# Expert down product as three fp32r products, with W_down's rows gathered per tile

## The diff under test

W_down is no longer loaded with the other weights. For each tile GpSimd gathers the 128 rows (4 KB each) of the tile's expert from HBM, three tiles ahead into four buffers that lie where W_down lay. ScalarE copies them to a rounded high part, VectorE subtracts for the low part; the same is done with the turned `hid`. The down product then has twelve fp32r matmuls from fixed addresses instead of four f32 ones from a register's offset. On VectorE the copy of y(t-1) stands ahead of the low part of W_down(t). The row numbers for the gather are worked out by two small operations after the routing plan. In the last layer (quantized linear) seven counting semaphores become one, with the same order.

```diff
     def fetch(self, sp, w, e):
...
-        sp.do.dma_start(w[:, begin:down], self.lo_out[:, 2 * e * W_GATE:2 * (e + 1) * W_GATE]).then_inc(*self.s.e_in.at(e, "lo"))
-        sp.do.dma_start(w[:, down:end], self.experts[e][:, 2 * W_GATE:]).then_inc(*self.s.e_in.at(e, "others"))
+        begin = e * W_EXPERT
+        sp.do.dma_start(w[:, begin:begin + 2 * W_GATE], self.lo_out[:, 2 * e * W_GATE:2 * (e + 1) * W_GATE]).then_inc(*self.s.e_in.at(e))
...
-        def down(t, base):
+        def down(t):
             bank, emptied = banks.take(("y", t), s.y, t)
-            pe.wait_ge(s.hidT, t)
+            pe.wait_ge(s.hidT, t, "hid")
+            pe.wait_ge(s.down_lo, "hid", t)
             if emptied:
                 pe.wait_ge(*emptied)
-            for k in range(KH):
-                ins = pe.do.matmul(bank[:, 0:D], self.hidT[t % 2][:, k, :], self.w[:, bass.ds(base + (2 * W_GATE + k * D), D)],
-                                   start=k == 0, stop=k == KH - 1)
-            ins.then_inc(*s.y_ps.at(t))
+            split_product(pe, bank[:, 0:D], lambda k: self.hidT[t % 2].pair(lambda a: a[:, k, :]),
+                          lambda k: self.w_split[t % 2].pair(lambda a: a[:, k * D:(k + 1) * D]), KH).then_inc(*s.y_ps.at(t))
...
             if t + 1 < N_TILES:
                 keep_x(t + 1)
-            act.wait_ge(s.hid_turned, t)
+            act.wait_ge(s.w_fetched[t % 4], t)
             if t >= 2:
                 act.wait_ge(s.y_ps, t - 2)
-            act.do.activation(self.hidT[t % 2][:, :, :], banks["hid", t][:, :].rearrange("p (k q) -> p k q", q=P), ACT.Copy).then_inc(
-                *s.hidT.at(t))
+            act.do.activation(self.w_split[t % 2].hi, self.w_raw[t % 4], ACT.Copy).then_inc(*s.hidT.at(t, "w"))
+            act.wait_ge(s.hid_turned, t)
+            act.do.activation(self.hidT[t % 2].hi[:, :, :], banks["hid", t][:, :].rearrange("p (k q) -> p k q", q=P), ACT.Copy).then_inc(
+                *s.hidT.at(t, "hid"))
...
+        def hidT_lo(t):
+            dve.wait_ge(s.hidT, t, "hid")
+            dve.do.tensor_tensor(self.hidT[t % 2].lo[:, :, :], banks["hid", t][:, :].rearrange("p (k q) -> p k q", q=P),
+                                 self.hidT[t % 2].hi[:, :, :].bitcast(F32), ALU.subtract).then_inc(*s.down_lo.at("hid", t))
+
+        def w_lo(t):
+            dve.wait_ge(s.hidT, t, "w")
+            dve.do.tensor_tensor(self.w_split[t % 2].lo, self.w_raw[t % 4], self.w_split[t % 2].hi.bitcast(F32), ALU.subtract).then_inc(
+                *s.down_lo.at("w", t))
+
         decode()
         x_lo(0)
         for t in range(N_TILES + 1):
+            if t:
+                hidT_lo(t - 1)
             if t < N_TILES:
                 dve.wait_ge(s.up_ps, t)
...
                 dve.do.tensor_copy(self.y[n % 3][:, :], banks["y", n][:, 0:D]).then_inc(*s.y.at(n))
+            if t < N_TILES:
+                if t >= 2:
+                    dve.wait_ge(s.y_ps, t - 2)
+                w_lo(t)
...
+        def fetch_w(t):
+            pool.wait_ge(s.plan, "w_row")
+            if t >= 4:
+                pool.wait_ge(s.down_lo, "w", t - 4)
+            pool.do.indirect_dma_start(self.w_raw[t % 4], None, self.w_down, bass.IndirectOffsetOnAxis(self.w_row[:, t:t + 1], 0),
+                                       bounds_check=E * P - 1, oob_is_err=False).then_inc(*s.w_fetched[t % 4].at(t))
...
         for t in range(3):
             fetch(t)
+        for t in range(3):
+            fetch_w(t)
         for t in range(N_TILES):
             if t + 3 < N_TILES:
                 fetch(t + 3)
+            if t + 3 < N_TILES:
+                fetch_w(t + 3)
             leave(t)
```

More of the change, by code:

```diff
@@ L180, in __init__ @@
             "all_places", "at_own", "slot", "tile_f", "tile", "row", "passed", "owner", "w_at", "hi_at", "over", "pair", "second",
-            "from_token", "to_pair"))])
+            "from_token", "to_pair", "w_row_f", "w_row"))])
         chunk, tile = range(2 * G // CHUNK), range(N_TILES)
@@ L184, in __init__ @@
             count(n, grid(chunk)) for n in ("row_hot", "tile_hot", "coded_row", "coded_group", "decoded"))
-        self.e_in = count("e_in", grid(range(E), ("lo", "others")) + [("gate_hi",), ("up_hi",)], 16)
+        self.e_in = count("e_in", grid(range(E)) + [("gate_hi",), ("up_hi",)], 16)
         self.gate_in = count("gate_in", grid(range(N_SPLIT)), 16)
@@ L191, in __init__ @@
         self.x_turned, self.gate_ps, self.up_ps, self.silu, self.hid, self.hid_turned, self.hidT, self.y_ps, self.y = (
-            count(n, grid(tile)) for n in (
+            count(n, grid(tile)) if n != "hidT" else count(n, grid(tile, ("w", "hid"))) for n in (
                 "x_turned", "gate_ps", "up_ps", "silu", "hid", "hid_turned", "hidT", "y_ps", "y"))
+        self.w_fetched = [count(f"w_fetched{i}", grid(tile[i::4]), 16) for i in range(4)]
+        self.down_lo = count("down_lo", [event for t in range(N_TILES + 1) for event in [
+            *[("hid", t - 1) for _ in range(min(t, 1))], *[("w", t) for _ in range(t < N_TILES)]]])
         self.y_in, self.y_scaled, self.y_half, self.y_added, self.y_first = count("y_in", grid(s, ("x", 0, 1)), 16), count("y_scaled", grid(s[1:], range(2))), count("y_half", grid(s[1:])), count("y_added", grid(s[1:])), count("y_first", grid(range(2)))
@@ L209, in __init__ @@
         self.bit_rstd = count("bit_rstd", grid(units, ("rstd", "shift")))
-        self.bit_var, self.bit_xn, self.bit_top, self.bit_a, self.bit_inv, self.bit_back, self.bit_z0, \
-            self.bit_z1, self.bit_z = (count("bit_" + n, grid(units)) for n in (
-                "var", "xn", "top", "a", "inv", "back", "z0", "z1", "z"))
+        self.bit_var, self.bit_xn = (count("bit_" + n, grid(units)) for n in ("var", "xn"))
+        self.bit_row = count("bit_row", grid(units, ("top", "a", "inv", "back", "z0", "z1", "z")))
         self.stored = count("stored", grid(units), 16)
@@ L445, in fetch @@
         sp.wait_ge(self.s.gate_left, N_SPLIT - 1, "lo")
-        begin, down, end = e * W_EXPERT, e * W_EXPERT + 2 * W_GATE, (e + 1) * W_EXPERT
-        sp.do.dma_start(w[:, begin:down], self.lo_out[:, 2 * e * W_GATE:2 * (e + 1) * W_GATE]).then_inc(*self.s.e_in.at(e, "lo"))
-        sp.do.dma_start(w[:, down:end], self.experts[e][:, 2 * W_GATE:]).then_inc(*self.s.e_in.at(e, "others"))
+        begin = e * W_EXPERT
+        sp.do.dma_start(w[:, begin:begin + 2 * W_GATE], self.lo_out[:, 2 * e * W_GATE:2 * (e + 1) * W_GATE]).then_inc(*self.s.e_in.at(e))
     def fetch_hi(self, sp, gate_hi, up_hi):
@@ L1263, in __init__ @@
         self.nc, self.free = nc, nc.sbuf_base + E_FIRST * W_EXPERT * 4
-        self.end = nc.sbuf_base + E * W_EXPERT * 4
+        self.begin, self.end = nc.sbuf_base, nc.sbuf_base + E * W_EXPERT * 4
         self.tile = stack.enter_context(nc.sbuf_tensor("w_moe", [P, E * W_EXPERT], F32))
@@ L1745, with __init__ @@
 class Experts:
-    def __init__(self, nc, stack, s, X, consts, gates, routed, places, w, xn_out, y_out, load_next):
+    def __init__(self, nc, stack, s, X, consts, gates, routed, places, w, w_down, xn_out, y_out, load_next):
         self.nc, self.s, self.consts, self.gates, self.hot, self.places, self.load_next = (
             nc, s, consts, gates, routed.hot, places, load_next)
-        self.xn_out, self.y_out = xn_out, y_out
+        self.xn_out, self.y_out, self.w_down = xn_out, y_out, w_down
         def sb(name, shape, dt=F32):
@@ L1764, in __init__ @@
         self.up_hi = X[:, :, :].rearrange("p g d -> p (g d)")
+        free = [w.begin + (e * W_EXPERT + 2 * W_GATE) * 4 for e in range(E)]
+        self.w_raw = [nc.alloc_sbuf_tensor_at(f"w_raw{i}_moe", [P, KH * D], F32, offset=free[i])[:, :] for i in (0, 1, 6, 7)]
+        self.w_split = [Split(nc, None, None, None, [nc.alloc_sbuf_tensor_at(
+            f"w_down{i}_{part}_moe", [P, KH * D], F32R, offset=free[2 * i + n])[:, :] for n, part in ((2, "hi"), (3, "lo"))]) for i in range(2)]
         self.ends = [sb(f"ends{i}", [P, 2 * E]) for i in range(2)]
@@ L1770, in __init__ @@
         self.to_pair, self.from_token = sb("to_pair", [P, N_TILES], U32), sb("from_token", [P, N_TILES], U32)
+        self.w_row_f, self.w_row = sb("w_row_f", [P, N_TILES]), sb("w_row", [P, N_TILES], U32)
         self.x_in = [sb(f"x_in{i}", [P, D]) for i in range(4)]
@@ L1776, in __init__ @@
             self.place, self.at_own = scratch("place", [P, G, E]), scratch("at_own", [P, 2, G, E])
-            self.passed, self.owner = scratch("passed", [1, N_TILES, E]), scratch("owner", [1, N_TILES])
+            self.passed, self.owner = scratch("passed", [P, N_TILES, E]), scratch("owner", [P, N_TILES])
             self.row_hot = [scratch(f"row_hot{i}", [P, CHUNK, P], BF16) for i in range(2)]
@@ L1783, in __init__ @@
         self.hid = [sb(f"hid{i}", [P, HID]) for i in range(2)]
-        self.hidT = [sb(f"hidT{i}", [P, KH, P]) for i in range(2)]
+        self.hidT = [Split(nc, stack, f"hidT{i}_moe", [P, KH, P]) for i in range(2)]
```

(43 more changed lines are left out.)

## The computation

```python
xf = x.reshape(N, D)                      # N = 4096, D = 256
routing = softmax(xf @ router_w.T)
top_w, top_i = top_k(routing, 2)          # then normalized and put into combine [N, 8]
g = einsum('nd,ehd->neh', xf, w_gate)     # HID = 512
u = einsum('nd,ehd->neh', xf, w_up)
h = silu(g) * u
y = einsum('neh,edh->ned', h, w_down)
out = einsum('ned,ne->nd', y, combine)
```

## Where the time went without the edit

| | before |
|---|---|
| time, median of 3 | 2455.37 us (2454.93 to 2455.67) |
| profiled execution, its own time | 2449.71 us |
| its span | 2447.6 us |
| PE, DVE, ACT, POOL busy | 93%, 71%, 55%, 36% |
| expert loop, 1090 to 1150 us: PE, DVE, ACT, POOL busy | 60.00, 17.12, 18.40, 24.59 us of 60 |
| granted TensorE clock there | 1.00 |
| first and last start of hid (L2020), 71 tiles | 962.9 and 1325.6 us |
| hid (L2020), x low part (L2009), y copy (L2028), each on VectorE | 692, 425, 425 ns |
| silu (L1904), hidT copy (L1910), x copy (L1889), each on ScalarE | 599, 599, 385 ns |

### Its profile

The page is one execution under the profiler, slowest core; times in us unless marked ns, Lnnn a source line. Parts: engine busy times, 40 slices in busy tenths (PEclk is TensorE's granted clock), DMA queues, the critical chain, the costliest instruction groups (busy, mean ns, idle before and its releaser), DMA issues. The chain is left out here.

```text
span 2447.6 us, 102597 instructions
## 1 busy us (share of the span) xinstructions
PE 2277.6 (93%) x43872; PEld 1863.5 (76%) x43872; DVE 1744.6 (71%) x3606; ACT 1351.1 (55%) x3754; POOL 870.3 (36%) x769
## 2 busy tenths in 40 slices
PE   7999999999988975999998799999999789999997
PEld 6888888888875554888886577777777578888886
DVE  5777777778786785222223688888888678888876
ACT  5656666666644543333332677777777255555555
POOL 3333333333322221333443633444423454333330
PEclk9999999999999986999999999999999999999998
DMA  6455555555423336111113688887777421222220
GB/s 205 139 157 157 154 151 158 157 148 160 104 74 98 107 109 262 51 48 49 48 50 101 189 237 245 233 232 224 229 215 207 145 88 72 80 80 81 80 81 28
DMA packets 220595, 332.48 MB, mean 136 GB/s; under 512 B 33640, under 2 KB 112108, under 8 KB 218864
## 3 DMA queue, kind: packets, MB, share of 16 engines
q1 hardware_dynamic: 213328, 309.12, 41.5%
q0 software_dynamic: 6816, 16.79, 2.1%
HBM read 170.72 MB, written 78.77 MB: 102 GB/s over the span
## 5 line engine op out<-in xcount | busy, mean ns | idle before, releaser
L868 ACT ACTIVATE prob_x<-ps_score_x,neg_max_x 128x257 f32<-128x257 f32 x1024 | 403.5, 480 | 200.8 <-DVE neg_max_x L940 200.3
L940 DVE TENSOR_REDUCE neg_max_x<-ps_score_x 128x2 f32<-128x514 f32 x512 | 328.8, 683 | 101.4 <-PE ps_score_x L747 100.2
L758 PEld LDWEIGHTS ps_v_x<-v_wide_x,probT_x 128*32 128x32 f32 x18432 | 288.1, 108 | 127.8 <-issue 119.4
L758 PE MATMUL ps_v_x<-v_wide_x,probT_x 128*32 128x68 f32 x18432 | 335.5, 223 | 25.0 <-issue 16.7
L964 DVE STREAM_TRANSPOSE probT_x<-prob_x 128x1152 f32<-128x1152 f32 x256 | 344.1, 1344 | 0.0
L1104 POOL TENSOR_TENSOR ctxT_x_lo<-ready,ctxT_x_hi 128x514 fp32r<-128x514 f32 x128 | 153.1, 1196 | 367.9 <-ACT ctxT_x_hi L847 299.0
L1104 POOL TENSOR_TENSOR split<-loaded,split 128x514 fp32r<-128x514 f32 x128 | 153.7, 1201 | 324.8 <-ACT split L847 314.2
L2603 POOL TENSOR_TENSOR cells_s<-cells_s,moved_s 128x512 f32<-128x512 f32 x128 | 174.6, 1378 | 261.0 <-DMA moved_s<-w_s 225.9
L1220 ACT ACTIVATE loaded<-loaded,neg_max_s 128x32 f32<-128x32 f32 x512 | 156.6, 308 | 124.6 <-DVE neg_max_s L1209 124.6
L240 PE MATMUL ps_x<-split,w_q_x_hi 128*128 128x258 f32 x1024 | 208.0, 300 | 11.7 <-POOL split L1104 8.8
L2020 DVE TENSOR_TENSOR hid_moe<-ps_up_moe,silu_moe 128x512 f32<-128x512 f32 x71 | 49.1, 692 | 202.6 <-PE ps_up_moe L240 202.6
(11 more groups left out here) (309 smaller groups left out, 5754.3 us busy)
## 6 DMA issues: line engine op xcount, KB each, us to landing
v_wide_x<-v_x SPq DMA_DIRECT2D x512, 76.5 KB, 2.2
v_out_x<-v_x SPq DMA_DIRECT2D x128, 306.0 KB, 4.2
v_wide_x<-v_out_x SPq DMA_DIRECT2D x512, 76.5 KB, 3.3
ready<-ctx SPq DMA_DIRECT2D x128, 257.0 KB, 3.6
loaded<-ctx SPq DMA_DIRECT2D x128, 257.0 KB, 4.1
moved_s<-w_s SPq DMA_DIRECT2D x256, 128.0 KB, 2.1
gate_whole<-moe_experts SPq DMA_DIRECT2D x32, 256.0 KB
lo_out<-gate_whole SPq DMA_DIRECT2D x32, 256.0 KB
```

The lines of the kernel that those rows point to most:

```text
L758: ins = pe.do.matmul(self.ps_v[r * T:(r + 1) * T, b % 2, :, :], self.probT[b % 3][:, r, n * T:(n + 1) * T], self.v_wide[b % 4][:, :, r, n, ...
L868: act.do.activation(self.prob[b % 3][:, r, 0:S], self.ps[:, r, 0:S], ACT.Exp, bias=self.neg_max[b % 2][:, r:r + 1]).then_inc(*s.exp.at(tag ...
L940: dve.do.tensor_reduce(self.neg_max[b % 2][:, r], self.ps[:, r, 0:S], AX_X, ALU.max, negate=True).then_inc(*s.neg_max.at(tag, b, half))
```

## A guess before measuring

The prediction took TensorE to bound the expert-tile loop: 2455.4 us less 23, plus 1 to 2 for the loop's ends, gave 2434 us, with a range of 2427 to 2451 leaving room for GpSimd giving back most of it.

## Measured

Run time went down by 0.84%.

The changed kernel took 2435.24 us (median of 7 runs, 2428.55 to 2443.64) where the kernel before took 2455.37 in the same comparison (7 runs, 2449.31 to 2465.39). The ratio is 0.9916, with a 95% interval from 0.9892 to 0.994: 0.8% faster, by 15 to 27 us. The profiled execution took 2436.74 us.

The account below looks back on a forecast made before the run.

Parts of the forecast that it names:

- The step that no gap hides the saving: In the expert-tile loop TensorE sets the pace, 5.18 us a tile, so what comes off its stream comes off the time.
- The price of the product: Down product of each tile: twelve fp32r matmuls take 1.40 us instead of 1.73, saving 0.33 us, 23 us over 71.
- The step that the added work runs beside: In the loop, ScalarE's 2.8 us and VectorE's 3.6 us of about 4.85 run beside TensorE, a tile ahead.
- The rival, GpSimd too slow: GpSimd's three DMAs in the loop pass 5.18 us a tile; at 5.6 us, 30 us more; chance of slower 0.14.
- the loop's ends: Before and after the expert-tile loop: 1 to 2 us added, the last tile's extra subtraction costing under 1 us.

## Afterwards

### Why the prediction was right, and its mis-sized terms

**Main cause, shown.** The kernel is 0.8% faster (2435.2 against 2455.4 us, ratio 0.9892 to 0.994) because TensorE bounds the expert loop and its down product got shorter: twelve fp32r matmuls, 0.118 us apart, replace eight f32 passes, 0.216 us apart. A tile went from 5.181 to 4.863 us, 22.3 us over 70 tiles. With the product alone put back to f32, and gathers, copies and fixed addresses kept, a tile took 5.176 us and the kernel 1.0008 of the time before (0.9993 to 1.0024). The Trainium skill ("FP8 and Floating Point Precision", section "TensorE Precision Notes") says that true FP32 takes four passes through the array. The trace agrees as far as it shows: an f32 matmul of 256 columns took two records of 0.216 us, 0.43 us in all, 3.7 times the 0.118 us of an fp32r one.

**The step that no gap hides the saving: right.** It was read from `hid` waiting 202.6 us for TensorE while TensorE's down product waited 0.8 us. After the change TensorE is still busy 60.00 of 60 us.

**The price of the product: right, in part by luck.** The forecast of 0.33 us saved a tile measured 0.32. It put the twelve matmuls at 1.40 us, from matmuls of the same form in mid-sequence. Up to the turning of `hid` they took 1.51, as the first stands 0.20 us ahead of the second; so the product by itself saved 0.22 us. Most of the rest came from a gap that the sum did not have: the product starts 0.14 us behind the turning of x, and 0.22 before.

**The step that the added work runs beside: right.** VectorE's subtractions took 0.68 and 1.22 us (estimates 0.7 and 1.4), ScalarE's copy 1.05 (1.2). Without the 1.22 us subtraction the loop took 340.2 us instead of 340.4.

**The rival, GpSimd too slow: did not happen.** Gathering rows of 4 KB took it 1.01 us, like 1.03 for rows of 1 KB. VectorE's subtraction from two SBUF operands did hold it up, but by 0.19 us a tile (the scatter took 1.22 us, and 1.03 with the subtraction gone), and that fell into GpSimd's idle time. The Trainium skill ("GPSIMD Engine Reference", section "Specifications") says that GpSimd's SBUF interfaces are shared with VectorE, with contention from VectorE instructions that have two SBUF inputs; those 0.19 us agree with it.

**The mis-sized term that counts: the loop's ends.** The prediction gave them 1 to 2 us and named only an extra subtraction of under 1 us. They cost 6.5: from the last `hid` to the next stage's first matmul 19.99 us passed, 13.48 before. Of that, 6.04 us are GpSimd's drain at the barrier that closes the stage, 10.25 us against 4.21; the other 0.5, by which the drain began later, is of the size that was forecast. An added drain of GpSimd after tile 62 took 8.74 us, cut the closing one to 3.10 and that stretch to 13.2 us, which shows the cause; it gained nothing, since the loop grew by 8.4 us as TensorE waited 5.5 us for rows and then ran at half its clock for a time. By these parts the sum is 2455.4 - 22.3 - 0.3 (the loop began that much earlier) + 6.5 = 2439.3 us. The measured median of 2435.2 lies 4 us lower and close to the forecast of 2434; that closeness is partly luck, for the interval of the ratio spans 12 us and the later stages differ by as much as 7 us between profiled executions.

**Open.** What a drain does with so much time was not found out. The lengths seen are mostly longer the more indirect DMAs (GpSimd's gathers and scatters) came since GpSimd's last drain or its last pause of over 3 us in the loop, but they do not lie on one line: since a pause 3.18 us for 1 DMA, 4.21 for 12, 8.74 for 82 and 10.25 for 100; since an added drain 3.10 for 18 and 9.35 for 99. What sets the pauses was not tried. So part of the 6 us may hang on where the pauses happen to fall: the last one lay 12 DMAs ahead of the end in the kernel before and 100 ahead in the changed one.

### What to carry to other kernels

Where one engine runs without a gap, price a change by start-to-start distances on that engine, if possible from the same instruction form elsewhere in the trace; here this gave 0.33 us a tile against 0.32 measured. Then add what happens at the end of the stage: look at each engine's drain at the closing barrier. GpSimd's grew by 6 us, a quarter of the loop's gain, when a third indirect DMA per tile was added. Before cutting the same engine further, look for the next limit: with eight of the twelve matmuls gone a tile fell only from 4.86 to 4.77 us. By the timeline TensorE then lost 0.24 us waiting for VectorE's `hid` ahead of turning it, and 0.57 us ahead of the next gate product, whose cause stays open.

### What the runs showed of the hardware

- GpSimd's drain took 3.1 to 10.3 us in or behind the loop of indirect DMAs, and 0.3 us at the median of a kernel's five barriers. In the changed kernel and four variants with the same 213 indirect DMAs and no added drain (product in f32, product cut, W_down's subtraction left out, both) it took 10.25 to 10.26 us each time, 100 DMAs behind a pause of 3.1 to 3.8 us that stood ahead of the 114th DMA in all of them; in the kernel before 4.21 us, 12 DMAs behind such a pause.
- An indirect gather of 128 rows cost GpSimd the same for 4 KB rows (1.01 us) as for 1 KB rows (1.03 us); only the landing took longer, 4.1 us against 2.8.
- An indirect scatter that began during VectorE's 1.22 us subtraction with two SBUF operands ended 0.9 us behind the end of that subtraction: it took 1.23 us where the two overlapped by 0.33 us (changed kernel) and 1.51 where they overlapped by 0.61 (product cut to the high parts). Beside the subtraction for the turned `hid`, which reads one operand from PSUM, it took 1.03 us, as alone (W_down's subtraction left out).
- TensorE's granted clock fell from 1.00 to 0.50 while it waited 5.48 us for a tile's rows (drain added after tile 62). From 1284 to 1288 us, when TensorE worked again without a gap, it was 0.50 (1.2 GHz), and 1.00 (2.4 GHz) from 1288 on. At 0.50 the fp32r matmuls of 256 columns stood 0.21 us apart, at 1.00 0.118.
